# Float32 B rows for sequence 0, the bfloat16 parts of the others made during its scan, and reordered lists

### Which function is being tuned?

```
xi, z = split(xn @ in_proj_w)                  # 256 channels each
xc  = silu(causal_conv(xi, 4 taps) + conv_b)
dbc = xc @ x_proj_w                            # 8 + 16 + 16 columns
dt  = softplus(dbc[:, :8] @ dt_proj_w + dt_proj_b)
Bm, Cm = dbc[:, 8:24], dbc[:, 24:]
h_t = exp(dt_t * A) * h_(t-1) + (dt_t * xc_t) * Bm_t     # 16 states per channel
y_t = sum over states of h_t * Cm_t, + xc_t * D_skip
out = x + (y * silu(z)) @ out_proj_w
```

### What was edited?

For sequence 0 the row of B is spread straight from float32, the weights being a column of the identity matrix. For sequences 1 to 3, ScalarE and TensorE make the three parts during the units of sequence 0: the remainders are built in a PSUM bank as identity x value minus identity x part. One ScalarE instruction per sequence replaces the copies of the dt rows and the B and C rows and the memset of ones (its bias is column 8 of the identity, so that row 8, which is zero, becomes one). GpSimd's first drive no longer waits for the splits. The lists of all four engines are reordered, from their start on; of these only the ends are shown.

```diff
+        B_ROWS = [U[q][32:32 + NS, :] for q in QS]
...
             def dt_late_half(q):
-                pe.wait_ge(low_made, q + 1)
+                pe.wait_ge(rows_taken, q + 1)
                 mm(PB[q], dtw[:, P:DI], LOW[q], start=True, stop=True)
 
             def dt_first_half(q):
-                pe.wait_ge(rest1, q + 1)
-                pe.wait_ge(bc_taken, q + 1)
+                pe.wait_ge(rows_taken, q + 1)
                 mm(PA[q], dtw[:, 0:P], LOW[q], start=True, stop=True).then_inc(dt_out, 1)
...
# TensorE's list, its end
-                    (up2, 1), (turn3, 3), (up1, 2), (gate2, 2), (first_down, 1), (up2, 2), (gate0, 3), (up0, 3),
-                    (gates, 0), (gate1, 3), (up1, 3), (first_down, 2), (gate2, 3), (turn4, 1), (up2, 3),
-                    (x_projection, 0), (first_down, 3), (turn4, 2), (inputs, 1), (inputs, 2), (dt_late_half, 0),
-                    (gates, 1), (turn4, 3), (gates, 2), (inputs, 3), (dt_first_half, 0), (x_projection, 1),
-                    (gates, 3), (x_projection, 2), (dt_late_half, 1), (dt_late_half, 2), (x_projection, 3),
-                    (dt_first_half, 1), (dt_first_half, 2), (dt_late_half, 3), (dt_first_half, 3)):
+                    (up2, 2), (turn4, 0), (up2, 3), (first_down, 2), (first_down, 3), (turn4, 1), (inputs, 0),
+                    (inputs, 1), (turn4, 2), (gates, 0), (turn4, 3), (inputs, 2), (gates, 1), (inputs, 3), (gates, 2),
+                    (x_projection, 0), (gates, 3), (dt_late_half, 0), (dt_first_half, 0), (x_projection, 1),
+                    (x_projection, 2), (dt_late_half, 1), (dt_first_half, 1), (x_projection, 3), (dt_late_half, 2),
+                    (dt_first_half, 2), (dt_late_half, 3), (dt_first_half, 3)):
...
# the spread of B in the second phase, and TensorE's part of the split
-                mm(bank_b, sel[:, s, :], ST[g], start=True, stop=True).then_inc(b_spread, 1)
+                if g == 0:
+                    mm(bank_b, eye[32:32 + NS, 32 + s:33 + s].to_broadcast([NS, P]), B_ROWS[g],
+                       start=True, stop=True).then_inc(b_spread, 1)
+                else:
+                    if s == 0:
+                        pe.wait_ge(stack3, g)
+                    mm(bank_b, sel[:, s, :], ST[g], start=True, stop=True).then_inc(b_spread, 1)
+
+            def first_rest(q):
+                pe.wait_ge(half_set, 1)
+                pe.wait_ge(stack1, q)
+                if q >= 2:
+                    pe.wait_ge(stack3, q - 1)
+                mm(bank_f, ident, U[q][:, :], start=True, stop=False, skip_group_check=True)
+                mm(bank_f, minus_half[:, :], ST[q], start=False, stop=False, skip_group_check=True).then_inc(rest1, 1)
+
+            def second_rest(q):
+                pe.wait_ge(stack2, q)
+                mm(bank_f, minus_half[:, :], ST[q], start=False, stop=True, skip_group_check=True).then_inc(rest2, 1)
...
-            pe.wait_ge(stack3, B)
+            pe.wait_ge(rows_taken, B)
...
# in the loop over units n = (g, s)
+                for q in QS[1:]:
+                    step = s - SPLIT_FROM - 2 * (q - 1)     # SPLIT_FROM = 4
+                    if g == 0 and step == 1:
+                        first_rest(q)
+                    if g == 0 and step == 2:
+                        second_rest(q)
...
# ScalarE, the first phase
-            def take_low(q):
-                activation(LOW[q][0:RANK], PA[q][0:RANK], ACT.Copy).then_inc(low_made, 1)
-            def take_bc(q):
-                activation(U[q][32:32 + 2 * NS], PA[q][32:32 + 2 * NS], ACT.Copy).then_inc(bc_taken, 1)
-            def take_stack(q):
-                activation(ST[q], PA[q], ACT.Copy).then_inc(stack1, 1)
-            def second_part(q):
-                activation(ST[q][64:P], tile(q, 6)[64:P], ACT.Copy).then_inc(stack2, 1)
+            def take_rows(q):
+                activation(U[q][:], PA[q], ACT.Identity, bias=eye[:, RANK:RANK + 1]).then_inc(rows_taken, 1)
...
# ScalarE, in the units of sequence 0, at step 0, 2 and 3 of a split
+            def first_part(q):
+                activation(ST[q], U[q][:], ACT.Copy).then_inc(stack1, 1)
+            def second_part(q):
+                activation(ST[q][64:P], bank_f[64:P], ACT.Copy).then_inc(stack2, 1)
+            def third_part(q):
+                activation(ST[q][96:P], bank_f[96:P], ACT.Copy).then_inc(stack3, 1)
...
# VectorE
-            def first_rest(q):
-                ve.tensor_tensor(tile(q, 6)[64:P], PA[q][64:P], ST[q][64:P], ALU.subtract).then_inc(rest1, 1)
-            def second_rest(q):
-                ve.tensor_tensor(ST[q][96:P], tile(q, 6)[96:P], ST[q][96:P], ALU.subtract).then_inc(stack3, 1)
...
# VectorE's list, its end
-                    (hidden0, 2), (hidden1, 1), (normalise3, 3), (hidden2, 1), (hidden1, 2), (convolve, 0),
-                    (add_first_ffn, 1), (hidden2, 2), (fourth_stats, 1), (hidden0, 3), (normalise4, 1), (hidden1, 3),
-                    (add_first_ffn, 2), (fourth_stats, 2), (hidden2, 3), (normalise4, 2), (first_rest, 0),
-                    (add_first_ffn, 3), (fourth_stats, 3), (second_rest, 0), (normalise4, 3), (convolve, 1),
-                    (convolve, 2), (first_rest, 1), (convolve, 3), (first_drive_input, 0), (first_rest, 2),
-                    (first_rest, 3), (second_rest, 1), (second_rest, 2), (second_rest, 3)):
+                    (fourth_stats, 1), (hidden1, 3), (hidden2, 2), (hidden2, 3), (normalise4, 1), (add_first_ffn, 2),
+                    (fourth_stats, 2), (add_first_ffn, 3), (fourth_stats, 3), (normalise4, 2), (normalise4, 3),
+                    (convolve, 0), (convolve, 1), (convolve, 2), (convolve, 3), (first_drive_input, 0)):
...
# GpSimd
-            def set_ones(q):
-                gp.memset(LOW[q], 1.0).then_inc(ones_set, 1)
...
             pool.wait_ge(xc_made, B)
-            pool.wait_ge(stack3, B)
             drive_apart(0, 0)
```

More of the change, by code:

```diff
@@ L42 @@
 TERMS = 6
+SMALL = 5
+SPLIT_FROM = 4
 EPS = 1e-5
@@ L98, in build @@
         sel = sb("sel", [P, NS, P], BF16)
+        minus_half = sb("minus_half", [P, P], BF16)
         negw = sb("negw", [P, 1])
@@ L148, in build @@
         BB = [XI[q][:, 1, :] for q in QS]
+        LOW = [U[q][0:RANK + 1, :] for q in QS]
         ST = [H[q][:, 0:T // 2].bitcast(BF16) for q in QS]
-        LOW = [U[q][0:RANK + 1, :] for q in QS]
+        B_ROWS = [U[q][32:32 + NS, :] for q in QS]
         PS = [ctx.enter_context(nc.psum_tensor(f"PS{q}", [P, 2, T], F32)) for q in QS]
@@ L189, in build @@
         x_chan, x_ffn, x_mamba, x_last = (sem(n) for n in ("x_chan", "x_ffn", "x_mamba", "x_last"))
-        shift_set, shift_set4, plain_made, x_plain, ones_set = (
-            sem(n) for n in ("shift_set", "shift_set4", "plain_made", "x_plain", "ones_set"))
+        shift_set, shift_set4, plain_made, x_plain = (
+            sem(n) for n in ("shift_set", "shift_set4", "plain_made", "x_plain"))
         h_made, h2_made, h2_diff, key_mixed, rec_mixed = (
@@ L212, in build @@
             sem(n) for n in ("xn_made", "xi_out", "conv_begun", "z_out", "z_silu", "conv_done", "xc_made"))
-        xp_out, low_made, stack1, rest1, stack2, stack3, dt_out = (
-            sem(n) for n in ("xp_out", "low_made", "stack1", "rest1", "stack2", "stack3", "dt_out"))
+        xp_out, rows_taken, dt_out, half_set, stack1, rest1, stack2, rest2, stack3 = (
+            sem(n) for n in ("xp_out", "rows_taken", "dt_out", "half_set", "stack1", "rest1", "stack2",
+                             "rest2", "stack3"))
         dt_made, du_first, du_made = (sem(n) for n in ("dt_made", "du_first", "du_made"))
@@ L218, in build @@
                              "y_summed"))
-        bc_taken, bc_stored = sem("bc_taken"), [sem(f"bc_stored{q}") for q in QS]
+        bc_stored = [sem(f"bc_stored{q}") for q in QS]
         c_loaded, b_loaded = [sem(f"c_loaded{r}") for r in range(RING)], [sem(f"b_loaded{r}") for r in range(2)]
@@ L259, in _ @@
             for q in QS:
-                sp.wait_ge(bc_taken, q + 1)
+                sp.wait_ge(rows_taken, q + 1)
                 sp.dma_start(bc_rows[q], U[q][32:32 + 2 * NS, :]).then_inc(bc_stored[q], 16)
@@ L413, in inputs @@
             def inputs(q):
-                pe.wait_ge(loaded_s, 80)
+                pe.wait_ge(loaded_s, 16 * SMALL)
                 pe.wait_ge(xn_made, q + 1)
@@ L471, in _ @@
             for step, unit in (
[L472 to L476, removed]
@@ L487, in _ @@
-                    (gates, 1), (turn4, 3), (gates, 2), (inputs, 3), (dt_first_half, 0), (x_projection, 1),
-                    (gates, 3), (x_projection, 2), (dt_late_half, 1), (dt_late_half, 2), (x_projection, 3),
-                    (dt_first_half, 1), (dt_first_half, 2), (dt_late_half, 3), (dt_first_half, 3)):
+                    (turn1, 0), (key_product, 0), (turn1, 1), (turn1, 2), (key_product, 1), (added, 0), (turn1, 3),
+                    (value_product, 0), (key_product, 2), (added, 1), (value_product, 1), (receptance_product, 0),
```

(89 more changed lines are left out.)

51 lines of the change are left out of this document (4 added, 47 removed).

### What did one profiled run look like?

One profiled execution on the slowest core, in us unless ns is written; L12 is line 12 of the kernel. 1 busy time (PEld: TensorE's weight loads), 2 busy tenths in 40 slices (PEclk: granted clock), 3 DMA queues, 4 the chain that ended last, 5 costly groups with the idle time before them and its releaser, 6 DMA issues.

```text
span 397.8 us, 3876 instructions
## 1 busy us (share of the span) xinstructions
PE 325.6 (82%) x1148; PEld 168.6 (42%) x1156; DVE 341.2 (86%) x514; ACT 224.6 (56%) x349; POOL 254.6 (64%) x185
## 2 busy tenths in 40 slices
PE   0799999999999997387567866688879878799987
PEld 0344458567766532032222422233435324335366
DVE  5799789576685795699999999989999999999672
ACT  2679788754244899654434443658534576444511
POOL 4536463322214200389999997999979999799510
PEclk9999999999999999589999999999989999999999
DMA  8200000000000002334323441333432344313001
GB/s 261 106 0 1 0 2 2 0 0 2 0 2 1 7 8 60 112 105 104 107 80 116 117 110 56 105 102 109 103 105 85 83 129 121 117 53 106 0 2 54
DMA packets 17575, 26.18 MB, mean 66 GB/s; under 512 B 1801, under 2 KB 6418, under 8 KB 17554
## 3 DMA queue, kind: packets, MB, share of 16 engines
q1 hardware_dynamic: 16210, 24.79, 21.3%
q10 hardware_dynamic: 1344, 1.14, 1.0%
HBM read 24.61 MB, written 1.31 MB: 65 GB/s over the span
## 4 chain that ended last, share of the span: by engine, by line
PE 31%; DVE 31%; issue 13%; POOL 12%; ACT 9%; DMA 1%; POOLq 0%; DVEq 0%; another core or an unknown queue 0%; SPq 0%; ACTq 0%
DVE SCR L1167 15%; DVE SCR L1155 7%; PE PS L317 7%; PE PS L310 6%; ACT PS L855 4%; POOL SCR L1363 4%; DVE SCR L950 3%; PE PS L406 3%; PE PS L401 2%; POOL XI L1363 2%; PE PS L531 2%; POOL SCR L1378 2%; POOL rstd L1288 2%; DVE stats L934 2%; PE PS L304 1%
## 5 line engine op out<-in xcount | busy, mean ns | idle before, releaser
L1167 DVE TENSOR_TENSOR_SCAN SCR<-PS,SCR 128x1024 f32<-128x1024 f32 x64 | 144.7, 2276 | 1.2 <-POOL SCR L1378 1.2
L855 ACT ACTIVATE PS<-DT,nega 128x511 f32<-128x511 f32 x128 | 83.1, 681 | 92.8 <-DVE SCR L1167 92.5
L1363 POOL TENSOR_TENSOR SCR<-SCR,PP 128x1024 f32<-128x1024 f32 x43 | 101.0, 2355 | 11.7 <-DVE SCR L1167 11.7
L531 PE MATMUL PS<-SCR,eye 128*128 128x512 f32 x176 | 84.9, 607 | 10.4 <-POOL SCR L1363 7.9
L1155 DVE TENSOR_TENSOR SCR<-DU,PS 128x1024 f32<-128x1024 f32 x48 | 57.4, 1195 | 1.3 <-PE PS L518 0.7
L1378 POOL TENSOR_TENSOR SCR<-DU,XI 128x512 f32<-128x512 f32 x32 | 40.5, 1268 | 24.2 <-DVE H L1109 24.2
L531 PEld LDWEIGHTS PS<-SCR,eye 128*128 128x128 f32 x176 | 33.1, 194 | 41.0 <-issue 25.8
L1363 POOL TENSOR_TENSOR XI<-SCR,PP 128x1024 f32<-128x1024 f32 x20 | 47.2, 2365 | 2.5 <-DVE SCR L1167 2.5
L518 PE MATMUL PS<-H,sel 128*128 128x512 bf16 x40 | 16.3, 408 | 33.0 <-DVE SCR L1155 32.8
L531 PE MATMUL PS<-XI,eye 128*128 128x512 f32 x80 | 39.1, 613 | 1.5 <-POOL XI L1363 1.2
L1282 POOL TENSOR_SCALAR rstd<-moments 128x4 f32<-128x4 f32 x19 | 6.4, 336 | 52.8 <-DVE moments L938 52.1
(11 more groups left out here) (168 smaller groups left out, 580.0 us busy)
## 6 DMA issues: line engine op xcount, KB each, us to landing
PP<-bc_rows SPq DMA_DIRECT2D x64, 256.0 KB, 3.2
XI<-bc_rows SPq DMA_DIRECT2D x16, 256.0 KB, 3.2
out_dram<-X SPq DMA_DIRECT2D x3, 256.0 KB, 3.7
ffn_int<-in_ffn_dram ACTq DMA_DIRECT2D x1, 576.0 KB, 7.0
X<-in_x_dram SPq DMA_DIRECT2D x2, 256.0 KB, 4.2
X<-in_x_dram ACTq DMA_DIRECT2D x2, 256.0 KB, 4.8
sel<-in_sel_dram SPq DMA_DIRECT2D x1, 512.0 KB
att<-in_att_dram SPq DMA_DIRECT2D x1, 256.0 KB, 7.0
```

The costliest lines, as they stand in the source:

```text
L531: last = mm(bank_y[:, h, :], ident, term_ring[n % TERMS][:, h, :], start=False, stop=(n % NS == NS - 1), skip_group_check=True)
L855: last = activation(decay_ring[n % 2][:, h, 1:T], DT[g][:, h, 1:T], ACT.Exp, scale=nega[:, NS * h + s:NS * h + s + 1])
L1167: ve.tensor_tensor_scan(flat(state_ring[r]), flat(decay_ring[r % 2]), flat(drive_ring[r]), 0.0, ALU.mult, ALU.add).then_inc(scanned, 1)
L1363: gp.tensor_tensor(term_ring[n % TERMS], state_ring[r], c_ring[r].unsqueeze(1).to_broadcast([P, DH, T]), ALU.mult).then_inc(weighed, 1)
```

### How fast was the old version?

| | us |
|---|---|
| median of 3 runs (lowest, highest) | 402.92 (402.63, 402.98) |
| profiled execution | 399.59 |
| its span | 397.8 |
| VectorE busy | 341.2 (86%) |
| TensorE busy | 325.6 (82%) |
| GpSimd busy | 254.6 (64%) |
| ScalarE busy | 224.6 (56%) |

### What was predicted before the run?

No engine was full from 140 to 170 us; the scans wait for the last softplus, and TensorE becomes the bound once gaps close. Sum: 402.9 - 5 + 1 = 398.9 us, 8 times in 10 between 395.0 and 402.5 us.

### Faster or slower?

Faster: a run takes 1.1% less time than it did.

| | before | after |
|---|---|---|
| median, us | 402.77 (399.12 to 402.98) | 397.10 (397.05 to 397.34) |
| ratio | | 0.9885, 95% interval 0.9854 to 0.9916 |
| profiled execution, its span, us | 399.59, 397.8 | 397.05, 395.3 |
| VectorE, TensorE, GpSimd, ScalarE busy, us | 341.2, 325.6, 254.6, 224.6 | 333.0, 341.9, 251.1, 222.6 |

The change makes the kernel faster by 5.7 us in the medians, but the two traces differ by only 2.5 us: the profiled execution of before is one of its short ones. That is taken up in the first experiment.

What follows compares the result with a forecast made beforehand.

Steps and rivals of the forecast that it cites:

- 5 us of gain: End of the opening: the last sequence's softplus about 5 us earlier, from removing the split's work and partly from the lists.
- this reordering: Opening's lists: putting the last sequence's first feed-forward ahead of the others' early projections is part of the 5 us.
- TensorE becomes the bound once the gaps close: Opening's end: TensorE keeps its split products, four taking 5.3 us, so not all removed work shortens the path.
- The price of the float32 spreads: Start of the scans: only the first two spreads are exposed, giving back at most 1.7 us, more likely 1.
- The bound of 2 x 0.74 us for one product: Sequence 0's spread: one float32 product costs at most 2 x 0.74 us, against 0.61 us for bfloat16.
- The row that the forecast took for the first spread: Scan start in the profile before: the bfloat16 spread of 0.61 us, used as the price to compare with.
- the first followed the memset at once: Scan start before the change: the first spread came at once after VectorE's memset at 162.09 us.
- all later spreads run under a scan and cost nothing: Scans of sequence 0: spreads after the first two are hidden under a scan, so no loss was counted.
- Nothing for ScalarE's nine copies among the units of sequence 0: Sequence 0: nine copies of about 0.6 us each count nothing, ScalarE being busy for 10.4 of 20 us.
- The way to a slower kernel: Opening's end: four convolutions in a row cost 3 us, ScalarE's copies another microsecond: 406 us; slower given 0.11.

Runs made afterwards that it cites:

- the first experiment: The kernel before, run unchanged to see its own spread; with the comparison's, 33 executions in three groups from 399.81 to 403.67 us.

### Why was the prediction right in its total and wrong in its terms?

The forecast was 398.9 us, within 395.0 to 402.5 us; 397.1 us were measured. The direction and the range held. Two of its terms were sized far too small, and they have opposite signs: 5 us of gain and 1 us of loss were forecast, 7.6 and 5.1 us measured between two traces. That the total came out near is in part luck, as the two errors work against each other; and of the 5.7 us between the medians the two traces hold only 2.5 us (the last paragraph).

**The main cause: a shorter opening.** The changed kernel is faster because its scans may begin earlier: the instruction that waits for the last softplus comes at 154.5 us, against 162.1 and 163.9 us in two traces of the kernel before. The forecast said 5 us; it is 7.6 to 9.5 us. Two parts of the change make this together. With the new code but the old order of steps the instruction comes at 158.6 us, 5.3 us earlier than before in the same session, but the kernel's time (400.6 us) can't be told from before; with the old code and the new order it comes at 167.8 us, 3.9 us later, and the kernel takes 404.8 us.

Why the new order helps the new code is read from VectorE: in the old order it has three convolutions to do from 136.2 us on, in the new one all four, but from 128.7 us on, and so it is done 3.4 us earlier (145.65 against 149.00). In the old order the chain of waits runs through these convolutions to their end at 149.0 us, then through TensorE's last projection and products of dt; with the whole change the chain is TensorE alone, one product behind another from 127.6 to 153.4 us. The other part of the 4.1 us between 158.6 and 154.5 us goes with TensorE's clock, which in the old order was already halved at 150.7 us, over that projection. In a trace with the same opening as the change but the clock halved from 151.9 us on, the instruction came at 155.6 us, so the clock is worth about 1 us here, by estimate. The forecast had named this reordering as part of the gain and had not priced it by itself. Its remark that TensorE becomes the bound once the gaps close held: it was busy for 13.35 of the 14 us from 140 to 154 us.

**The price of the float32 spreads, "at most 1.7 us, more likely 1", was the step that failed.** Measured: 5.1 us, nearly all in three places. First, two spreads of sequence 0's rows of B stand bare between the softplus and the first scan; each took 2.07 us against 0.61 us for the bfloat16 product, together 2.9 us. The bound of 2 x 0.74 us for one product came from a row whose mean mixes products at both clocks; the first spreads all run at the halved clock (0.50 granted from 154 to 162 us). The profile of before could have told: its bfloat16 spreads took 0.61 us at the start of the scans and 0.39 us some 10 us later, and its granted clock was 0.81 in the mean from 140 to 170 us. The row that the forecast took for the first spread, 0.61 us at 164.02 us, is the second one; of the first, the trace has only the weight load, at 162.09 us. That the first followed the memset at once is true all the same.

**That all later spreads run under a scan and cost nothing failed as well.** This step looked at VectorE alone. TensorE's own queue had to hold the longer spread, the skip products and the terms, and it was full: from the spread at 164.6 us to the one that ended at 173.3 us it had no pause. The spread ahead of the fifth scan (unit 4) came 1.1 us too late for VectorE, and another late one cost 0.9 us at the ninth (unit 8). With the rows of B of sequence 0 rounded once and spread by bfloat16 products, which is less exact, and all the rest of the change kept, the three losses vanish together and the kernel takes 391.8 us, a span of 390.4 against 395.3 us. At unit 4 the halved clock has a part: it ended at 167.3 us there, against 170.6 us with the change, and where it ended at 168.5 us, with the spreads still float32, VectorE waited 0.54 us there instead of 1.10. With the splits begun four units later the loss at unit 8 goes (the step from the scan ahead is 3.31 us again, not 4.17) and 0.33 us come at unit 12, so that one needs both the longer spread and the split's products.

**Nothing for ScalarE's nine copies among the units of sequence 0: held.** With the bfloat16 spread, where these copies are all still made, every scan of sequence 0 starts 7.46 or 7.47 us earlier than before the change, without any loss on the way.

**The way to a slower kernel, four convolutions in a row at the end that put off the opening's end, didn't come.** (Its sum was also off: 402.9, 3 and 1 us make 406.9 us, not 406.) The convolutions do run in a row, 17.0 us without a gap, but from 128.7 us on; before, the last three began at 137.5 us.

**How much of the 5.7 us between the medians is the change at a like clock.** Of the kernel before, 33 executions of one session spread from 399.8 to 403.7 us, the short ones at a mean granted clock of 0.970 to 0.974, the long ones at 0.953 to 0.962. The changed kernel's four executions lie within 0.3 us, at 0.970 and 0.974. Its trace is at 0.970; against a trace of before at 0.974 it saves 2.5 us, against one at 0.966 4.3 us. In the second of these TensorE fell to half its clock at 152.4 us, over the last projection, which the last products of dt wait for; in the changed kernel's trace it fell at 153.5 us, when all these products were done. So this opening, which ends earlier, escaped the slower clock in this trace. It need not: with only the skip products moved, and the same opening, the clock fell at 151.9 us in one execution, which took 401.3 us against a median of 396.8. Four executions are too few to say that the changed kernel has no long ones. Traces show a gain of 2.5 to 4.3 us; the rest, up to the measured 5.7, goes with the mean clock of the executions, and no trace shows where it arises.

### What carries over to other kernels?

When work leaves a phase, ask whether the order of the instructions can now be better: here neither taking the split out of the opening nor the new order made a gain that could be measured alone, and together they made 1.15%. Price a product at the start of a phase by rows from that very place, as the clock may be halved there, and add up the queue of the engine that does it, not only the cover that another engine offers. When executions of one program spread, look at the granted clock of each before setting two traces side by side.

### What was not expected of the hardware?

- A float32 spread from 16 partitions took 2.07 us at half clock and 1.12 us at full clock; the bfloat16 product from 128 partitions took 0.61 and 0.39 us. The Trainium skill, page "FP8 and Floating Point Precision", section "TensorE Precision Notes", has true FP32 go through the array in four passes; the trace of the kernel before agrees: at full clock the next product began 0.22 us after a bfloat16 product of 512 columns did, and float32 products of 512 columns from 128 partitions took 0.86 us each in a row, four times as much. That only 16 of 128 rows are used brought nothing: a product from 128 partitions that stood by itself took 1.13 us at full clock, the spread 1.12 us.
- TensorE's clock fell to half in the changed kernel at 153.5 us, though TensorE had been busy for 13.35 of the 14 us before 154 us. From there it stayed halved for 17.1 us, through a time in which TensorE was busy for 4.9 of 8 and then 6.7 of 8 us.
- The unchanged kernel's time spreads by 3.9 us, or 1%, in one session, along with its mean clock.
